# Eighteen expert weight pieces cast to bf16 ahead of time, and four moves in the order of work

## The diff under test

- `pre_cast` casts piece `n` of 18 from the float32 weights to a bf16 tensor `wpre` in memory, from GpSimd's queue, three per pair of heads in `hp` 1 to 6. They are the four second-layer pieces of expert 0 and every second piece from there up to the first layer of expert 4 (9, 11, ..., 35 of 64). `load_piece` reads these from `wpre`.
- In the feed-forward loop `h_second` of the tile before stands ahead of `x_first`, and `silu` and `gated` of slice 1 stand right behind `gate_up(t, 1)`.
- `z_transpose(2)` is issued after the loop's last `h_second`.
- The x loads 4 to 15 are issued in turn with the transposes, and `scale_bq` comes after the fourth `stats`.
- `PACE` is 1.1 for the middle heads and 0.4 for the last.

```diff
--- before.py
+++ after.py
@@ -93,7 +93,7 @@
              "gw3", "gpd", "sac", "sb2", "ted", "ved", "sed", "std0", "std1",
              "stx0", "stx1", "pod", "scs", "zfs"]
 SEM_GROUPS = {"rings": 8, "osr": 2, "b2l": 1, "wfs": 3, "xts": 8, "xrs": 3, "b2s": 2, "oss": 3, "gas": 4,
-              "fin": 4, "zbo": 2, "ztr": 4, "zrf": 1, "x2l": 4, "xld": 8, "xtr": 4, "rowl": 3, "qbo": 3, "wqk": 2,
+              "fin": 4, "zbo": 2, "ztr": 4, "zrf": 1, "pre": 2, "x2l": 4, "xld": 8, "xtr": 4, "rowl": 3, "qbo": 3, "wqk": 2,
               "wvl": 1, "cst": 2, "sot": 2, "wdt": 1, "sld": 2, "xml": 2, "x1o": 2}
 SEM_NAMES += [f"{g}{i}" for g, n in SEM_GROUPS.items() for i in range(n)]
 
@@ -250,8 +250,6 @@
             load_x(i)
         for t, h in ((identf, "ident"), (bqs, "bq_act"), (bks, "bk_act")):
             k_con = done_by(A.dma_start(out=t[:], in_=dram[h].ap()), p.cst0, 16)
-        for i in range(4, NX):
-            load_x(i)
         k_wqk, k_wv = {}, {}
 
         def load_wqk(hp, free=None):
@@ -292,6 +290,7 @@
                 in_=AP(z.tensor, z.offset, [list(z.ap[0]), [0, 4], [1, D]])), p.zfs, 16)
 
         nzero = [0]
+        npre = [0]
 
         def scale_bq():
             after(V, k_con)
@@ -322,7 +321,12 @@
             k_xT[i] = done_by(Y.dma_start_transpose(
                 out=xnT[:].rearrange("p (j s) -> p j s", j=ND)[:, :, i * 128:(i + 1) * 128],
                 in_=xnb[i % 4][:]), p.xtr[i % 4], 16)
-            if i + NX < NT:
+            if i < NX - 4:
+                load_x(i + 4)
+            if i + NX < NT and i >= NX - 4:
+                if i == NX - 4:
+                    for j in range(NX, i + NX):
+                        load_x(j)
                 load_x(i + NX)
 
         k_xr, k_xq, k_xin = {}, {}, {}
@@ -627,12 +631,12 @@
                 in_=o_[:].rearrange("p (c d) -> p c d", c=4)), p.sot[u % 2], 16)
 
         wt = [0.35 + shape(n)[1] / 512 for n in range(NS)]
-        PACE = (1.25, 1.1, 1.08, 1.08, 1.08, 1.08, 0.85, 0.5)
+        PACE = (1.25, 1.1, 1.1, 1.1, 1.1, 1.1, 0.85, 0.4)
         psum_ = sum(wt[n] * PACE[STEPS[n][0]] for n in range(4, NS))
 
         for i in range(4):
             stats(i)
-            if i == 0:
+            if i == 3:
                 scale_bq()
         wgen = weights()
         wleft = [True]
@@ -701,6 +705,9 @@
             if kc == 1 and qt >= 1 and 1 <= hp < 4:
                 zero_rows(nzero[0])
                 nzero[0] += 1
+            if 1 <= hp < 7 and (qt, kc) in ((1, 0), (2, 2), (3, 2)):
+                l1.pre_cast(npre[0], k_ex[n])
+                npre[0] += 1
             if hp == NP - 1 and len(k_wdT) < ND and (n - 40 * hp) % 5 == 0:
                 if not k_wdT:
                     after(Y, k_pd[NP - 1], k_vd[3], *k_wd)
@@ -869,10 +876,12 @@
             if end:
                 l1.first_weights(*(k_rfree[NU + t - i] for i in range(3)))
             gated(t, 0)
-            x_first(t + 1)
             if prev:
                 h_second(t - 1, 2)
+            x_first(t + 1)
             gate_up(t, 1)
+            silu(t, 1)
+            gated(t, 1)
             norm_x(t + 2)
             if t >= 3:
                 l1.z_row(t - 3, gg[(t - 3) % 2][:])
@@ -880,8 +889,6 @@
             gate_up(t, 2)
             if end:
                 l1.z_transpose(0, k_gu[t, 1])
-            silu(t, 1)
-            gated(t, 1)
             gate_up(t, 3)
             silu(t, 2)
             h_first(t, 0)
@@ -902,7 +909,6 @@
             h_second(t, 1)
             if end:
                 l1.scale_first(3, None)
-                l1.z_transpose(2)
             if prev:
                 gate_half(t - 1, 0)
             if t >= 2:
@@ -924,6 +930,7 @@
         l1.z_row(l - 2, gg[(l - 2) % 2][:])
         l1.scale_first(4, None)
         h_second(l, 2)
+        l1.z_transpose(2)
         l1.z_transpose(3)
         l1.coefficients(0, l - 1)
         l1.first_chunk({0: k_h[l, 3], 1: k_h[l, 3], 2: k_h[l, 4], 3: k_h[l, 4],
@@ -1609,6 +1616,8 @@
 SLOTS = NE * CAP
 HALF = CAP // 2
 K0 = 4
+NPRE = 18
+PRE = {k: n for n, k in enumerate([4, 5, 6, 7] + [9 + 2 * i for i in range(NPRE - 4)])}
 
 
 def make_l1(nc, dram, pq, lay, pfx="e_"):
@@ -1833,6 +1842,15 @@
                                 p.ved)
             V.drain()
 
+        k_pre = {}
+
+        def pre_cast(n, k_when):
+            k = next(k for k in PRE if PRE[k] == n)
+            e, i = k // 8, k % 8
+            s_ = w1_h.ap()[e, i] if i < 4 else w2_h.ap()[e, i - 4]
+            after(G, k_when, k_pre.get(n - 2))
+            k_pre[n] = done_by(G.dma_start(out=dram["wpre"].ap()[n], in_=s_), p.pre[n % 2], 16)
+
         piece_tok = {}
         piece_free = {}
         piece_next = [0]
@@ -1847,6 +1865,9 @@
                 after(G, piece_free[k - 8])
             sem = p.rings[k % 8]
             s_ = w1_h.ap()[e, i] if i < 4 else w2_h.ap()[e, i - 4]
+            if k in PRE:
+                s_ = dram["wpre"].ap()[PRE[k]]
+                after(G, k_pre[PRE[k]])
             piece_tok[k] = done_by(G.dma_start(out=ring[i][:], in_=s_), sem, 16)
 
 
@@ -2415,6 +2436,7 @@
 
         l1.begin, l1.row_stats, l1.z_row = begin, row_stats, z_row
         l1.z_transpose, l1.z_direct, l1.coefficients = z_transpose, z_direct, coefficients
+        l1.pre_cast = pre_cast
         l1.first_weights, l1.scale_first, l1.first_chunk = (
             first_weights, scale_first, first_chunk)
         l1.run = run
@@ -2439,7 +2461,8 @@
               ("os", [SLOTS, D])]
 
 
-_INTERNALS_BF = [("wd_pre", [FFN_I, D]), ("xs", [SLOTS, D]), ("zr", [S, D])]
+_INTERNALS_BF = [("wd_pre", [FFN_I, D]), ("xs", [SLOTS, D]), ("zr", [S, D]),
+                 ("wpre", [NPRE, 128, 4096])]
 
 
 def build_fused():
```

## The program it belongs to

```python
def fp4_quant_dequant(x):              # blocks of 16 along the last dim
    xb = x.reshape(shape[:-1] + (shape[-1] // BLOCK, BLOCK))
    scale = jnp.maximum(jnp.max(jnp.abs(xb), axis=-1, keepdims=True) / 6.0, 1e-12)
    idx = jnp.searchsorted(_MID, jnp.abs(xb / scale))
    return (_GRID[idx] * jnp.sign(xb / scale) * scale).reshape(shape)

x = L0_attn_x                          # 8 sequences, 2048 tokens, 1024 wide
# --- layer 0 ---
xn = _layernorm(x, axis=-1)
s = causal_attention(xn, Wq, bq, Wk, bk, Wv, bv)         # 16 heads of 64
gate = fp4_linear(xn, w_gate)                            # 2816 x 1024
y = fp4_linear(xn, w_up)
g = _silu(fp4_linear(silu(gate) * y, w_down))
x = x + s * g
# --- layer 1 ---
xn = _layernorm(x, axis=-1)
s = ssm(xn, A_w, B_w, C_w, D_w, out_w)     # h = c * scan(a, d * b), 1024 wide
# experts: top 2 of 8, each gelu(tokens @ W1.T + B1) @ W2.T + B2, hidden 2048
g = _silu(moe(xn))
x = x + s * g
```

## The kernel as it stood

| | |
|---|---|
| time, median of 3 runs | 2010.64 us (1990.04 to 2018.78) |
| profiled execution | 1972.63 us, span of the slowest core (1) 1971.1 us |
| spans, cores 0 to 7 | 1953.0, 1971.1, 1952.6, 1969.8, 1945.2, 1959.9, 1961.2, 1948.1 us |
| busy on core 1 | TensorE 89%, VectorE 58%, ScalarE 41%, GpSimd 13% |
| attention, feed-forward, gates, experts, rest (core 1) | to 582, 1094, 1218, 1770 and 1971 us |
| TensorE's waits for second-layer pieces (core 1) | 7, together 39.4 us; the longest, in expert 0, 23.7 us |
| VectorE from 799.29 to 804.78 us (core 1) | product of gate and up; four operations of x's quantization from 800.06 to 803.48 us; then the two of `h_second` |
| TensorE busy from 1218 to 1276 us, cores 0 to 7 | 53.36, 34.05, 48.49, 38.62, 56.23, 53.76, 55.91, 56.38 us |

### Its profile

How to read it: one execution, slowest core, us unless ns; L and a number is a source line. 1 busy time by engine, 2 the same in 40 slices (tenths; PEclk the granted TensorE clock), 3 DMA queues, 4 the chain that set the end, 5 groups by cost and what they waited for, 6 DMA issues and landing times.

```text
span 1971.1 us, 28589 instructions; the slowest of 8 cores (1945.2 to 1971.1 us)
## 1 busy us (share of the span) xinstructions
PE 1745.8 (89%) x9920; PEld 886.4 (45%) x9920; DVE 1135.0 (58%) x1553; ACT 813.6 (41%) x1145; POOL 259.7 (13%) x400
## 2 busy tenths in 40 slices
PE   2799999998858999999997997599999999999977
PEld 1354444444323444444443444355665566554433
DVE  4487888888747788888887592011001100126887
ACT  3567677777843333333332352111221122117742
POOL 3000000000000010101102154000000000003445
PEclk9899999999979999999999998799999999999989
DMA  9656787665782444444339789999999999948977
GB/s 219 148 144 190 212 183 162 138 139 120 155 170 55 116 111 99 114 107 116 101 78 248 193 254 210 159 128 193 188 199 195 189 188 199 199 127 276 281 232 237
DMA packets 292455, 333.62 MB, mean 169 GB/s; under 512 B 213456, under 2 KB 230096, under 8 KB 284112
## 3 DMA queue, kind: packets, MB, share of 16 engines
q1 hardware_dynamic: 269728, 221.41, 44.5%
q0 software_dynamic: 22144, 110.21, 28.1%
q10 hardware_dynamic: 432, 0.07, 0.0%
HBM read 285.09 MB, written 71.30 MB: 181 GB/s over the span
## 4 chain that ended last, share of the span: by engine, by line
PE 52%; DMA 14%; DVE 12%; ACT 6%; issue 4%; SPq 4%; DVEq 3%; POOL 2%; another core or an unknown queue 1%; ACTq 0%; POOLq 0%
PE psum L2218 12%; DMA e_ring<-w2p 10%; PE psum L1937 6%; PE psum L590 6%; PE psum L479 5%; PE psum L790 5%; PE psum L818 4%; PE psum L564 3%; PE psum L2191 3%; DVE a_bm L395 2%; PE psum L502 2%; PE psum L2383 2%; SPq L708 2%; DMA a_hqT<-a_qb 2%; ACT a_qb L406 2%
## 5 line engine op out<-in xcount | busy, mean ns | idle before, releaser
L790 PE MATMUL psum<-a_wgu,a_xqT 128*128 128x512 bf16 (+1 forms) x1536 | 313.0, 364 | 23.6 <-DMA a_xqT<-a_qb 17.1
L577 ACT ACTIVATE a_ex<-psum 128x1024 bf16<-128x1024 f32 (+1 forms) x320 | 280.8, 897 | 106.0 <-PE psum L564 52.6
L2228 DVE TENSOR_TENSOR e_ost<-psum,e_b2b 128x512 f32<-128x512 f32 x64 | 43.5, 690 | 461.8 <-PE psum L2218 408.6
L2201 ACT ACTIVATE e_hTe<-psum,e_b1s 128x576 bf16<-128x576 f32 x128 | 94.8, 741 | 419.6 <-PE psum L2191 419.6
L2191 PE MATMUL psum<-e_xTe,e_ring 128*128 128x288 bf16 x2048 | 254.7, 288 | 11.6 <-DMA e_xTe<-xs 11.6
L2218 PE MATMUL psum<-e_ring,e_hTe 128*128 128x512 bf16 x1024 | 228.1, 386 | 41.0 <-DMA e_ring<-w2p 39.4
L790 PEld LDWEIGHTS psum<-a_wgu,a_xqT 128*128 128x128 bf16 x1536 | 150.6, 98 | 184.2 <-issue 30.2
L2191 PEld LDWEIGHTS psum<-e_xTe,e_ring 128*128 128x128 bf16 x2048 | 200.7, 98 | 66.5 <-issue 15.2
L590 PE MATMUL psum<-a_ex,a_vs 128*65 128x512 bf16 (+3 forms) x640 | 176.3, 358 | 20.9 <-ACT a_sT L598 20.8
L479 PE MATMUL psum<-a_xnT,a_wqk 128*128 128x512 bf16 x512 | 149.1, 393 | 45.8 <-DMA a_xnT<-a_xnb 40.7
L818 PE MATMUL psum<-a_wdT,a_hqT 128*128 128x512 bf16 x704 | 161.2, 386 | 28.6 <-DMA a_hqT<-a_qb 28.6
(11 more groups left out here) (182 smaller groups left out, 2095.9 us busy)
## 6 DMA issues: line engine op xcount, KB each, us to landing
e_ring<-w1p POOLq DMA_DIRECT2D x32, 1024.0 KB, 30.7
e_ring<-w2p POOLq DMA_DIRECT2D x32, 1024.0 KB, 24.7
a_row<-wgu SPq DMA_DIRECT2D x44, 512.0 KB, 4.1
os<-e_ost SPq DMA_DIRECT2D x32, 512.0 KB, 4.9
a_row<-wd_flat SPq DMA_DIRECT2D x22, 512.0 KB, 4.7
xs<-a_zero POOLq DMA_DIRECT2D x9, 1024.0 KB, 14.5
a_xt<-x SPq DMA_DIRECT2D x16, 512.0 KB, 7.4
s<-a_so SPq DMA_DIRECT2D x32, 256.0 KB, 2.5
```

The source lines that it names most:

```text
L577: k_ex[n] = done_by(A.activation(pair(ex[n % 3], c, 512, 2, w), pair(pq[2 * (n % 2)], c, 512, 2, w), AF.Exp), p.sed)
L790: inst = T.matmul(pq[b + gu][:, 0:hw], xqT[t % 2][:, j * 128:(j + 1) * 128], wgu[:, o + j * hw:o + (j + 1) * hw], start=(j == 0), stop=(j ...
L2201: k_bank[b] = k_bank[b + 1] = k_h[e] = done_by(A.activation(hTe[:, hc * CAP:(hc + 1) * CAP].rearrange("p (n c) -> p n c", n=2), two_banks( ...
```

## Expected

It took the slowest core to set the time, with experts at DMA share 1.0 or more. Gains 8 + 14 + 5 + 4 - 5 = 26 us gave 1935; against 1971, 36 us (1.8%); from 2010.64, 1972 us, range 1935 to 2008.

## Timing with the edit

The kernel now needs 6.0% more time.

The kernel after the change takes 2128.66 us (median of 4 runs, 2102.35 to 2185.93) against 2002.87 us before (1990.04 to 2018.78): a ratio of 1.0605, with a 95% interval of 1.0515 to 1.0695. It is slower by 6%. The profiled execution has a span of 2100.8 us on its slowest core (6), and the eight cores lie between 1990.0 and 2100.8 us, where before they lay between 1945.2 and 1971.1 us.

A forecast was written before the change was run, and what follows sets the result against it.

The forecast's parts named there:

- charge for the casts in attention: Attention: eighteen casts move some 54 MB more, but row loads run three deep, so a loss of only 5 us.
- The way to the other side: Attention: casts starve VectorE of rows, some 10 us in each of six heads, about 2035 us; slower by over 2%: 0.06.
- Feed-forward: Down product: its 28.6 us wait for transposed h mostly goes, as h's second half is quantized earlier; 14 us on every core.
- Experts: Expert stage: shorter waits for second-layer pieces as half the loads shrink; about 8 us, and some 24 us more on core 1.
- Start and seams: Start: moving the ninth x load gives about 5 us; the z transpose and new pace about 4 us more.
- The slowest core: Whole kernel: the metric is the slowest core; cores other than core 1 set the end, about 1961 us against 1971.

## Review

### Why the prediction was wrong

The prediction was 1972 us, in a range of 1935 to 2008 us, from a sum of gains in the experts, in the feed-forward network and at the start, less a small charge for the casts in attention. (The 1.8% of its sum would give 1974 us.) Measured were 2128.66 us. No gain of the sum but that of the experts came about, and the charge was ten times too small.

- **Main cause.** The kernel is 6% slower first of all because the casts issued in attention hold up the DMAs that bring VectorE its weight rows and carry its quantized rows away. With the casts alone it took 3.7% longer (interval 2.6 to 4.7%). Nine casts in the pairs of heads 1 to 3, where GpSimd also issues nine zero fills of the experts' slot memory, 1 MB each, moved the end of attention from 582 to 644 us on the mean of the cores; the same nine in pairs 4 to 6 moved it to 587 us, and the early nine with the fills moved out of their way to 592 us. After the change single transfers of rows took up to 47 us from issue to landing on the core whose attention ended last, where its longest had been 13.2 us and its medians about 4 us. VectorE waited 81 us for them there, and TensorE waited 21 to 84 us, depending on the core, for attention's output in VectorE's queue, against about 1 us before. Why the transfers take so long is not shown.
- **The step that failed on it** was the charge for the casts in attention: row loads run three deep, so only 5 us. The casts cost 52 us on the mean core even when the cast pieces were never read. Three buffers cover landings near the median; in the stretch with the fills single transfers were held up far longer. The prediction had set the casts' 54 MB beside DMA shares of 0.59 to 0.89, but a mean share does not show what a single transfer meets.
- **The way to the other side was named, and was too small.** The prediction had given, as its strongest case for slower, casts that starve VectorE of rows by 10 us in each of six pairs of heads, with an end at 2035 us. The mechanism is the one that came, and 52 to 61 us in attention are near its 60 us, but they came mostly in the three pairs with fills, and with the other losses the kernel took 2128.66 us. Slower by over 2% had been given a chance of only 6%.
- **Feed-forward.** Forecast was a gain of 14 us on every core, since the second half of h's quantization no longer stood behind x's first half on VectorE. The wait of TensorE that it aimed at did go (28.6 to 5.7 us), but the stretch grew from 481 to 501 us, and to 504 us with that move alone. The missed step is that x's first half was not in the way: it covered ScalarE's part of h's quantization. With the move alone VectorE waited 44.0 instead of 21.1 us for that part. In the change, which also moved the SiLU and the product of slice 1 forward, it waited 25.9 us for it and 38.0 instead of 15.1 us for ScalarE's SiLU. TensorE's waits moved to VectorE's product of gate and up (40.3 us on the slowest core).
- **Experts.** A gain of 8 us on most cores and 24 us more on core 1 were forecast. Core 1 went from 548 to 518 us and its waits for second-layer pieces from 39.4 to 9.1 us, near the forecast. With the casts alone cores 0 to 3 took 520 us, 16 us less than before. After the whole change the median core had about 532 us, as before, and one core took 614 us. Cores with 580 us and more also came with casts never read (588 and 593 us) and with no casts (580 us), so they are not shown to be the casts' doing; their cause stays open.
- **Start and seams.** A gain of 9 us was forecast from moving the ninth x load out of the queue, from the later z transpose and from the new pace of VectorE's weight work; with the whole change less its casts attention ended 12 us later. The first product did start 8 us earlier, but the second group of tokens came no sooner (54.59 against 53.41 us). The rest of it, with TensorE waiting 8.5 to 10.0 us for attention's output in VectorE's queue, fits the quicker pace in the middle heads; that was not tried alone. The 12 us and the 52 us of the casts do not add up: together they are 55 us.
- **The slowest core.** The sum was made for one core, and the metric takes the worst. Attention ended 26 to 91 us late, depending on the core. In the profiled executions the mean span rose by 82 us and the slowest by 130 us. Attention and feed-forward carry the slowest core to about 2064 us (core 2, whose attention ended last); the other 37 us of the 130 come from the 77 us that core 6 lost in the experts, and the cause of those is open.

### What to carry to other kernels

A background transfer has to be placed by what else is in flight in that stretch, and its cost read from the longest landing of the transfers that others wait for, not from a mean DMA share or a median landing. Before an operation is moved forward in an in-order queue, ask which wait the operation ahead of it was covering: two halves that go through another engine in turn belong interleaved. On several cores, a gain on one core can be lost if the same change adds scatter between them.

### What the runs showed of the hardware that was not expected

- With nine casts in the pairs of heads 4 to 6 a DMA share of 0.98 cost core 3 nothing; with nine in pairs 1 to 3 one of 0.95 cost it 30% of TensorE's busy time (127 us against 182 us from 190 to 390 us). In the longest stall after the change (core 2, 350 to 395 us) the packets of SyncE's queue took 186 ns each in place of 42 ns, while the bytes per second fell to 100 GB/s.
- After the change, of the cores 0 and 1, 2 and 3, 4 and 5, 6 and 7, one lost 30 us or more beside its neighbour: attention ended at 664 and 616, 673 and 609, 647 and 608, 626 and 656 us. With the nine early casts two pairs were nearly even, 649 and 664, 661 and 667 us. The Trainium skill says in "HBM Reference", section "Specifications (TRN2)", that the two cores of a pair share the bandwidth of their memory. The uneven pairs after the change would fit that, but the even ones speak against a simple rule, and no run here had a core of a pair idle, so it is not shown.
- The experts' stall on single cores, 565 to 649 us against 515 to 558 us on the others, came in profiles with and without casts. With the 18 casts issued in the feed-forward loop and read in the experts, core 2 had a DMA share of 1.23 there and moved 57 GB/s (1360 to 1420 us), where its packets of SyncE's queue took 0.961 x 16 x 60 us / 2606 = 354 ns each.
